# Layer kernel: transposes of x, u and keys by DMA, and a chunk's FFN one chunk later

**Trace summary.** How to read it: one execution, slowest core, us unless ns; L and a number is a source line. 1 busy time by engine, 2 the same in 40 slices (tenths; PEclk the granted TensorE clock), 3 DMA queues, 4 the chain that set the end, 5 groups by cost and what they waited for, 6 DMA issues and landing times.

```text
span 2156.6 us, 64154 instructions
## 1 busy us (share of the span) xinstructions
PE 2066.7 (96%) x25170; PEld 1150.4 (53%) x25170; DVE 1712.8 (79%) x3146; ACT 1077.3 (50%) x1847; POOL 1306.6 (61%) x1258
## 2 busy tenths in 40 slices
PE   4999999999999999999999999999999999999998
PEld 3555555555555555555555555555555555555554
DVE  7877778887778877788877788777788777888776
ACT  4455545555445545445554455454455554555543
POOL 5665566655666655666556666656656556665565
PEclk8999999999999999999999999999999999999999
DMA  3232213332123331133321233311233221333212
GB/s 123 61 80 65 58 35 78 78 78 54 45 58 78 78 74 50 32 78 78 78 59 56 42 78 78 78 51 37 70 78 78 64 58 35 78 78 78 54 45 60
DMA packets 190860, 141.27 MB, mean 66 GB/s; under 512 B 147056, under 2 KB 147184, under 8 KB 190832
## 3 DMA queue, kind: packets, MB, share of 16 engines
q1 hardware_dynamic: 190832, 140.88, 25.8%
HBM read 72.68 MB, written 34.60 MB: 50 GB/s over the span
## 4 chain that ended last, share of the span: by engine, by line
PE 75%; DVE 8%; issue 6%; POOL 5%; ACT 4%; DMA 1%; POOLq 0%; DVEq 0%; ACTq 0%; SPq 0%
PE ps_r L827 29%; PE ps_o L827 19%; PE ps_y L970 6%; PE ps_o L1000 6%; PE ps_r L930 5%; PE ps_y L947 4%; POOL u_round L350 3%; PE ps_r L789 3%; PE ps_t L958 2%; PE ps_t L984 2%; POOL s_diag L395 2%; DMA kt_hi<-k_hi 1%; DVE u_pair L691 1%; ACT phi_e L499 1%; ACT phi_e L494 1%
## 5 line engine op out<-in xcount | busy, mean ns | idle before, releaser
L357 POOL TENSOR_TENSOR o_sb<-both,xb 128x512 f32<-128x512 f32 x128 | 162.1, 1267 | 338.3 <-DVE both L583 338.3
L735 DVE TENSOR_TENSOR a_sb<-ps_r,causal 128x512 f32<-128x512 f32 x512 | 317.8, 683 | 34.2 <-PE ps_r L930 34.2
L494 ACT ACTIVATE phi_e<-ps_r,g_neg 128x512 f32<-128x512 f32 x256 | 175.9, 687 | 321.3 <-PE ps_r L827 317.7
L403 POOL TENSOR_TENSOR k_lo<-phi_k,k_hi 128x512 f16<-128x512 f32 x128 | 170.6, 1333 | 180.0 <-ACT k_hi L503 180.0
L663 DVE SCALAR_TENSOR_TENSOR phi_k<-phi_e,phi_scale,phi_z 128x512 f32<-128x512 f32 x128 | 162.5, 1270 | 127.4 <-ACT phi_e L499 127.4
L550 ACT ACTIVATE ffn<-ps_o,tok_scale 128x512 f32<-128x512 f32 x128 | 88.0, 688 | 315.7 <-PE ps_o L1000 164.0
L419 POOL TENSOR_TENSOR y_lo<-y_sb,y_hi 128x512 f16<-128x512 f32 x128 | 148.0, 1156 | 121.8 <-ACT y_hi L537 121.8
L350 POOL TENSOR_TENSOR u_round<-u_pair 128x256 f32<-128x256 f32 x256 | 180.8, 727 | 53.2 <-DVE u_pair L691 50.8
L496 ACT ACTIVATE phi_z<-ps_r,phi_scale,g_qk 128x512 f32<-128x512 f32 x256 | 197.3, 771 | 0.0
L683 DVE TENSOR_TENSOR z_cum<-z_cum,phi_q 128x512 f32<-128x512 f32 x128 | 184.3, 1440 | 15.0
L827 PE MATMUL ps_r<-xt_hi,wk_hi 128*128 128x512 f16 x512 | 194.1, 379 | 2.0 <-DVE wp_lo L634 2.0
(11 more groups left out here) (200 smaller groups left out, 4670.0 us busy)
## 6 DMA issues: line engine op xcount, KB each, us to landing
x_in<-in_L_attn_x_dram SPq DMA_DIRECT2D x32, 1024.0 KB, 7.1
z_cum<-den_rows SPq DMA_DIRECT2D x128, 256.0 KB, 4.5
out_dram<-o_sb SPq DMA_DIRECT2D x32, 1024.0 KB, 5.2
kt_hi<-k_hi SPq DMA_TRANSPOSE x128, 2.5
kt_lo<-k_lo SPq DMA_TRANSPOSE x128, 2.4
phi_q<-in_L_attn_Wq_dram SPq DMA_DIRECT2D x1, 1024.0 KB, 7.4
phi_k<-in_L_attn_Wk_dram SPq DMA_DIRECT2D x1, 1024.0 KB, 9.7
z_cum<-in_L_attn_Wv_dram SPq DMA_DIRECT2D x1, 1024.0 KB, 11.8
```

What stands on the lines that cost most here:

```text
L357: pool.tensor_tensor(o_sb[:, t, :], both[:, 0, :], xb[:, t, :], ALU.add).then_inc(o_ready, 1)
L403: pool.tensor_tensor(k_lo[:, m, :], phi_k[:, m, :], k_hi[:, m, :], ALU.subtract).then_inc(klo_ready[m], TILES)
L494: act.activation(phi_e[:, m % 2, :], ps_p[m % 2], ACT.Relu, scale=g_neg[:, w:w + 1]).then_inc(parts, 1)
L735: dve.tensor_tensor(a_sb[:, m, :].rearrange("p (h n) -> p h n", h=HPB), ps_r[:, :, m * CHUNK:(m + 1) * CHUNK], causal[:, :].unsqueeze(1).b ...
```

**Starting point.**

| quantity | before |
|---|---|
| time of the runs, median | 2158.54 us |
| time of the profiled execution | 2158.27 us |
| its span in the profile | 2156.6 us |
| TensorE matmul busy | 2066.7 us (96%) |
| VectorE busy | 1712.8 us (79%) |
| GpSimd busy | 1306.6 us (61%) |
| ScalarE busy | 1077.3 us (50%) |
| chain of waits: TensorE, VectorE | 75%, 8% |
| idle of TensorE ahead of the transposes of u | 46.4 us |
| idle of TensorE ahead of the transposes of x | 12.0 us |
| hardware DMA queue | 140.88 MB, 25.8% of 16 engines |

**Reference program.**

```python
xn = _layernorm(x)
q, k, v = xn @ Wq.T, xn @ Wk.T, xn @ Wv.T
phi_q, phi_k = elu(q) + 1, elu(k) + 1                  # by head, in chunks of 128 tokens
kv = einsum('bhncd,bhnce->bhnde', phi_k, vh)           # a chunk's state; S_prev, Z_prev: sums of earlier chunks
A = where(tril, einsum('bhncd,bhnsd->bhncs', phi_q, phi_k), 0.0)
num = einsum('bhncs,bhnse->bhnce', A, vh) + einsum('bhncd,bhnde->bhnce', phi_q, S_prev)
den = A.sum(-1) + einsum('bhncd,bhnd->bhnc', phi_q, Z_prev) + EPS
attn = (num / den[..., None]) @ Wp.T + bp

xh = xn @ H                                            # Hadamard, 512
scale = clip(max(abs(xh), axis=-1), 1e-5) / 7
xq = clip(round(xh / scale), -8, 7) * scale
ffn = xq @ ternary(weight).T
out = x + attn + ffn
```

**Change tried.** x is split into high and low float16 parts before it is transposed (xh, xl, written by ScalarE and VectorE), and the parts are transposed by DMA; u is rounded, cast to float16 by ScalarE and transposed by DMA. TensorE transposes nothing within the steps. The key parts are made and sent earlier, the FFN product of a chunk stands in the next chunk (that of the last one in the next group), the third and fourth value projections stand in the first two chunks, the tile of the residual that is needed early has a buffer of its own, and all engines have a new order.

```diff
+            def turn_high(t):
+                sp.dma_start(xt_hi[:, :, cols(t)], xh[:, t, :], transpose=True).then_inc(x_turned, 16)
+
+            def turn_low(t):
+                sp.dma_start(xt_lo[:, :, cols(t)], xl[:, t, :], transpose=True).then_inc(x_turned, 16)
...
-                        sp.dma_start(turned[:, :, m * P:(m + 1) * P], source[:, m, :], transpose=True).then_inc(k_turned, 16)
+                def turn_k(ready, source, turned, m):
+                    sp.wait_ge(signs_loaded, 16)
+                    sp.wait_ge(ready[m], TILES * (i + 1))
+                    sp.dma_start(turned[:, :, m * P:(m + 1) * P], source[:, m, :], transpose=True).then_inc(k_turned, 16)
+
+                for m in range(KC):
+                    if m == 2 and not first:
+                        store(i - 1)
+                    turn_k(khi_ready, k_hi, kt_hi, m)
+                    turn_k(klo_ready, k_lo, kt_lo, m)
 
...
+                def turn_q(j):
+                    sp.wait_ge(signs_loaded, 16)
+                    sp.wait_ge(q_cast[j], i + 1)
+                    sp.dma_start(qt[:, j % 2, :, :], q16[:, j % 2, :], transpose=True).then_inc(qt_ready[j], 16)
+
+                turn_q(0)
+                turn_q(1)
+                if not last:
+                    for t in range(TILES):
+                        sp.wait_ge(signs_loaded, 16)
+                        sp.wait_ge(xhi_ready[t], i + 1)
+                        if t == 0:
+                            sp.wait_ge(v_full, TILES * (i + 1))
+                        turn_high(t)
+                turn_q(2)
+                for t in range(TILES):
+                    if t == 2:
+                        turn_q(3)
+                    if not last:
+                        sp.wait_ge(signs_loaded, 16)
+                        sp.wait_ge(xlo_ready[t], i + 1)
+                        turn_low(t)
 
...
             act.activation(had[:], signs[:], ACT.Copy).then_inc(had_done, 1)
 
-            def high_part(i, t):
-                act.wait_ge(xt_full, TILES * i + t + 1)
-                wait(act, v_full, TILES * i)
-                act.activation(xt_hi[:, :, cols(t)], ps_x[t].rearrange("p (c n) -> p c n", c=KC),
-                               ACT.Copy, scale=X_SCALE).then_inc(xhi_ready, 1)
-
-            def layer_norm_apply(i, t):
+            def layer_norm_apply(i, t, hi_ready):
 
                 if t == 0:
                     act.wait_ge(ln_rstd, 2 * (i + 1))
+                    wait(act, x_turned, 16 * 2 * TILES * i)
+                act.activation(xh[:, t, :], x_in[:, t, :], ACT.Identity, scale=rstd[:, t:t + 1],
+                               bias=shift[:, t:t + 1]).then_inc(hi_ready, 1)
                 act.activation(xn[:, t, :], x_in[:, t, :], ACT.Identity, scale=rstd[:, t:t + 1],
                                bias=shift[:, t:t + 1]).then_inc(xn_ready, 1)
 
...
-                            act.activation(k_hi[:, m, :], phi_k[:, m, :], ACT.Copy).then_inc(khi_ready[m], TILES)
+                        if w == 1 and m == 0 and not first:
+                            drain_ffn(i - 1, TILES - 1)
+                        if w == 1 and m == 2:
+                            key_high(0)
+                            key_high(1)
+                        elif w == 1 and m == 3:
+                            key_high(2)
+                        elif w == 0 and m == 0:
+                            key_high(3)
...
+                def round_off(j):
+                    act.wait_ge(u_ready, TILES * i + j + 1)
+                    wait(act, ffn_full, TILES * i + j - 1)
+                    wait(act, qt_ready[(j + 2) % TILES], 16 * (i + j // 2))
+                    act.activation(q16[:, j % 2, :], u_round[:, j, :], ACT.Copy, bias=-ROUND).then_inc(q_cast[j], 1)
+
+                def next_x(t):
+                    if not last:
+                        layer_norm_apply(i + 1, t, xhi_ready[t])
+
+                hadamard_odd(0)
                 values(0)
-                hadamard_odd(0)
-                values(1)
                 hadamard_odd(1)
...
+                round_off(0)
+                next_x(0)
                 values(2)
...
+                next_x(1)
+                round_off(1)
+                next_x(2)
+
+                y_high(0)
+                values(3)
+                drain_ffn(i, 0)
+                round_off(2)
+                next_x(3)
+
+                y_high(1)
+                drain_ffn(i, 1)
+                round_off(3)
+
+                y_high(2)
+                drain_ffn(i, 2)
+                y_high(3)
 
...
-            def low_part(i, t):
-                dve.wait_ge(xhi_ready, TILES * i + t + 1)
-                dve.scalar_tensor_tensor(out=xt_lo[:, :, cols(t)], in0=ps_x[t].rearrange("p (c n) -> p c n", c=KC),
-                                         scalar=X_SCALE, in1=xt_hi[:, :, cols(t)],
-                                         op0=ALU.mult, op1=ALU.subtract).then_inc(xlo_ready, 1)
+            def low_part(i, t, lo_ready):
+                dve.wait_ge(xn_ready, TILES * i + t + 1)
+                dve.tensor_tensor(xl[:, t, :], xn[:, t, :], xh[:, t, :], ALU.subtract).then_inc(lo_ready, 1)
...
                     dve.tensor_tensor(qz[:, m, :], z_cum[:, m, :], phi_q[:, m, :], ALU.mult).then_inc(qz_ready, 1)
+                    if m < 3 and not last:
+                        layer_norm_stats(i + 1, m)
...
                     dve.tensor_tensor(s_sum[:], ps_kv.rearrange("p (c n) -> p c n", c=KC),
                                       s_sum[:], ALU.add).then_inc(s_ready, 1)
 
-                for j in range(TILES):
-                    for m in range(KC):
-                        mask_scores(j, m)
-                    if j == 0:
-                        quantise(2)
-                    if j >= 2:
-                        add_projections(i, j - 2)
-                    if j == 2:
-                        quantise(3)
-                    if j == TILES - 1 and not last:
-                        low_part(i + 1, 0)
-                        low_part(i + 1, 1)
-                    add_state(j)
-                    divide(j)
-                if not last:
-                    low_part(i + 1, 2)
-                    low_part(i + 1, 3)
-                add_projections(i, TILES - 2)
+                def next_low(t):
+                    if not last:
+                        low_part(i + 1, t, xlo_ready[t])
+
+                for m in range(KC):
+                    mask_scores(0, m)
+                add_state(0)
+                quantise(1)
+                divide(0)
+
+                for m in range(KC):
+                    mask_scores(1, m)
+                add_state(1)
+                quantise(2)
+                next_low(0)
+                next_low(1)
+                divide(1)
+
+                for m in range(KC):
+                    mask_scores(2, m)
+                add_projections(i, 0)
+                add_state(2)
+                next_low(2)
+                quantise(3)
+                divide(2)
+
+                for m in range(KC):
+                    mask_scores(3, m)
+                add_projections(i, 1)
+                add_state(3)
+                next_low(3)
+                divide(3)
+                add_projections(i, 2)
 
...
+            def ternary_layer(i, j):
+                pe.wait_ge(qt_ready[j], 16 * (i + 1))
+                if j == 0:
+                    pe.wait_ge(v_ready, TILES * (i + 1))
+                else:
+                    pe.wait_ge(both_ready, TILES * i + j)
+                for k in range(KC):
+                    mm = pe.matmul(ps_o[:], qt[:, j % 2, k, :], tern_t[:, k, :],
+                                   start=(k == 0), stop=(k == KC - 1))
+                mm.then_inc(ffn_full, 1)
+
...
+                        if w == 1 and m == 0 and not first:
+                            ternary_layer(i - 1, TILES - 1)
                         if w == 1 and m == 2 and not first:
                             project_out(i - 1, TILES - 1)
...
                     transpose_ternary()
 
+                hadamard(0)
+                hadamard(1)
                 project_v(0)
-                hadamard(0)
-                project_v(1)
-                hadamard(1)
                 denominators()
                 hadamard(2)
                 hadamard(3)
-                project_v(2)
+                project_v(1)
...
 
-                    pe.wait_ge(u_ready, TILES * i + j + 1)
-                    pe.wait_ge(s_ready, 5 * i + j + 1)
+                    if j < 2:
+                        project_v(j + 2)
+                    else:
+                        project_out(i, j - 2)
+                    key_values(j)
+                    carried_values(j)
                     if j:
-                        pe.wait_ge(qt_ready, TILES * i + j)
-                    for k in range(KC):
-                        last_t = pe.transpose(ps_qt[:, cols(k)], u_low16[:, j, k * P:(k + 1) * P], ident16[:])
```

(173 more changed lines are left out.)

94 lines of the change are left out of this document (36 added, 58 removed).

**Outcome.** Faster: a run takes 3.8% less time than it did.

The changed kernel took 2076.89 us (median of 4 runs, 2075.52 to 2077.43) against 2158.07 us for the kernel before (median of 4): a ratio of 0.9624, 95% interval 0.9608 to 0.9641. That is 81 us, or about 2.6 us for each of 31 steady groups.

A forecast was written before the change was run, and what follows sets the result against it. TensorE was taken as the limit: 4.4 us a group saved (2018 us if all kept), less 1.5 to 3 us returned with VectorE a second limit, leaves about 2.2 us, 70 us in all: 2085 us, range 2025 to 2145.

The forecast's parts named there:

- The transposes and the wait ahead of them are worth 4.4 us a group: TensorE, per group: transposes of u 1 us, of x 1.9 us, and the 1.50 us wait ahead of the first go.
- 1.5 to 3 us of it come back, leaving 2.2 us: Per group: VectorE's longer chunks and new wait at the denominators return 1.5 to 3 of 4.4 us; about 2.2 us remain.
- VectorE becomes the limit in the chunks, with up to 3 us more for low parts at 1.45 us each: Chunks 1 and 2: VectorE needs 7 to 8 us against TensorE's 6.7; low parts of x read two SBUF tiles.
- 1 to 1.5 us of new wait ahead of the denominators, from the statistics and from the value projection taken away in front: TensorE at the denominators: three layer-norm statistics delay the last q times z product, TensorE arrives a projection earlier; 1 to 1.5 us.
- The transposes of x land in time: Group's end: DMA transposes land about 2.4 us after issue, covered by last chunk's values and a projection, about 3.6 us.

**Why the prediction was right in its result and wrong in part of its reasons.**

The main cause of the outcome: TensorE sets the time before and after, and its stream lost 2.9 us of transposes and a wait of 1.5 us a group, of which 1.75 us came back as two new waits. With sixteen unused transposes of x put back on TensorE alone, a group grew by 1.75 us, the two waits shrank by 1 us in all, and the kernel took 2145.7 us in place of 2076.9 us; 54 us of that are the longer groups, the rest a slower start and three groups in which TensorE stood still for about 2 us.

- *The transposes and the wait ahead of them are worth 4.4 us a group.* Right as a gross figure: all three terms left the trace. But only part of the wait needed the transposes to go: one value projection moved ahead of them in the old kernel removed the whole of that wait, and 20 of its 46 us came back in other places (2137.5 us).
- *1.5 to 3 us of it come back, leaving 2.2 us.* 1.75 us came back, leaving 2.67 us; 2085 us were forecast and 2077 us measured. The size was near, in part by luck: the largest part of what was to come back, up to 3 us of VectorE in the chunks, did not, and 0.73 us came from a wait that was not forecast.
- *VectorE becomes the limit in the chunks, with up to 3 us more for low parts at 1.45 us each.* Wrong, and this is the step that failed. The low part took 0.68 us on average, as from PSUM before, and TensorE waits in none of the last three chunks. The row of 1.45 us, a product of two SBUF tiles, was not the price of such an operation: it stood beside a k_lo of GpSimd (the low part of the keys) already in the trace before, and in the changed kernel the same product takes 0.69 us for itself and 1.44 us beside a k_lo. The price was read from VectorE's rows alone, where GpSimd's showed the overlap. It can be met: in the run with the second value projection put back ahead of the denominators, two low parts beside GpSimd took 2.36 us.
- *1 to 1.5 us of new wait ahead of the denominators, from the statistics and from the value projection taken away in front.* The wait came and measured 1.02 us, and of its two reasons the projection is right: TensorE comes 2.53 us earlier after the queries, VectorE's last product only 0.18 us later, and 1.74 us lay between them before. The statistics are not shown to make it: with them moved back it stayed at 31.7 us in all (32.3 us with them), VectorE waited 40.0 us for ScalarE instead, and the kernel took 2118.1 us. What keeps it open is work of GpSimd beside VectorE's loop over the queries: with the low key parts cut to 8 columns the wait fell to 3.4 us (2050.2 us), and with a single k_tok (GpSimd's sum of the transposed key parts) moved away from VectorE's last phi_q to 12.0 us (2057.6 us). Whether the statistics have a part in those 12.0 us, no run shows. Such hold-ups are not new, as the kernel before had them in each product of q and z; but TensorE came too late there to meet them. Putting the projection back gave 2094.0 us, since VectorE's way from there to the first masks has next to no slack.
- *The transposes of x land in time.* Right: 2.4 us to landing, and no wait ahead of the next projections.
- *Not foreseen:* 0.73 us a group ahead of the first scores. The value projection that now stands directly before them fills a bank that the scores write, and ScalarE must read it first; the third projection, in another bank, stood between them before. That reading rests on the kernel, where the scores wait for that read, and on the two timelines (read done at 1023.09 us, scores from 1023.19 us); in the run with that projection put back ahead of the denominators the wait was gone.

**What to carry to other kernels.**

Where one engine's stream is nearly gapless, count what a change takes from that stream by starts, and then ask of each chain that runs beside it how much slack it has left at the next meeting point. Here the slack of 1.74 us ahead of the denominators stood in the trace before, against 2.6 us taken from in front of them. Before a duration is used as a price, look at what the engine that shares a path was doing at that moment, and compare with a row where it was idle. In this kernel a wait at a meeting point was not mended by filling it, since the chain behind it had next to no slack; it was mended by making that chain shorter, as the one k_tok moved away did (19 us for one line moved).

**What the runs showed of the hardware.**

VectorE operations with two tiles in SBUF and operations of GpSimd hold each other up in these traces. A phi_q takes 0.73 us, and 1.36 us where a k_tok of GpSimd began 0.34 us earlier: it ends 0.54 us after the k_tok. The scan of the keys took 1.31 us on average before, where GpSimd stood idle beside the four scans of the group from 1037 us, 2.12 us in the changed kernel, where GpSimd works beside it, and 1.72 us with the low key parts cut. GpSimd's o_sb (the residual sum) took 2.19 us beside a scan at 995.55 us of the changed kernel, and 1.27 us at 1050.38 us, where VectorE was idle. The Trainium skill, SBUF — State Buffer, section "Who interferes with whom", says that a VectorE instruction with two SBUF inputs contends with a GpSimd instruction that reads SBUF. The Trainium skill has in the same section that the port pair which the two share is an exclusive lock, and that the order of issue decides which of them is blocked. The end of phi_q 0.54 us behind that of k_tok agrees; in the run with the statistics moved back phi_q began within 0.01 us of the k_tok, and again it was phi_q that ended 0.54 us later, after 1.70 us.

Twelve more DMA transposes a group, with the DMA engines' share up from 25.8% to 39.0%, landed 2.4 us after their issue and cost TensorE no wait. Of those of the keys, kt_lo landed after 2.4 us before and 2.5 us in the changed kernel, kt_hi after 2.5 and 3.1 us.
